# Late attention pairs, layer 1 scaling and layer 0 borders reordered, and unused identity products on TensorE

### Which function is being tuned?

```python
x = L0_attn_x                                     # (4, 1024, 256)
xn = _layernorm(x)
x = x + _L0_attn_ref(xn, ...)                     # selective scan: z gate, W_out
      + _L0_ffn_ref(xn, ...)                      # shared expert (256 -> 512 -> 256)
                                                  # + top 2 of 8 routed experts of the same size
xn = _layernorm(x)
x = x + _L1_attn_ref(xn, ...)                     # 16 heads of 16, ALiBi bias, full softmax
      + _L1_ffn_ref(xn, ...)                      # top 2 of 8 experts (256 -> 1024 -> 256),
                                                  # 160 slots per expert and group
```

### What was edited?

- Layer 0: the token list is finished before the last group's output product, and GpSimd gathers the first two blocks of rows inside that stage.
- The wait for the last routed rows to be stored moves from the end of the routed stage to GpSimd in the shared stage. The shared weights are loaded as one column block and the rest, each with a semaphore of its own.
- Layer 1: the q weights are scaled after tile 16 instead of before tile 0.
- Late pairs: the sums are laid out over 128 partitions instead of 96, and inverted in eight pieces between the maxima of pairs 25 and 26. Broadcast loads are issued one pair later, each after the next pair's maxima have landed.
- `keep_busy` issues 128x128 identity products whose result nobody reads: 16 before the routed rows, 20 in the shared stage, 20 before layer 1's tiles, 4 before each of the first slot tiles, and 4 before each of attention's first 24 score units.

```diff
+def keep_busy(nc, bank, const, count):
+
+    for n in range(count):
+        nc.tensor.matmul(bank[:, 0:P], const["ident"], const["ident"], start=True, stop=True)
...
+            pool.wait_ge(token_ready, 1)
+            for s in range(XN):
+                pool.wait_ge(xn_stored[s], stored(NT // XN - 1))
+            for s in range(2):
+                weights["start"]["gather"](pool, s, s)
...
-                place(g - 1)
-            place(GROUPS - 1)
-            nc.tensor.matmul(ps_table, const["ones"], zeros[:], start=False, stop=True).then_inc(table_done, 1)
+                if g < GROUPS - 1:
+                    place(g - 1)
+                if g == GROUPS - 2:
+                    place(GROUPS - 2)
+                    place(GROUPS - 1)
+                    nc.tensor.matmul(ps_table, const["ones"], zeros[:], start=False, stop=True).then_inc(table_done, 1)
...
-            dve.wait_ge(table_done, 1)
-            step(V.tensor_copy(T[:, 0:2 * NB], ps_table))
-            step(V.scalar_tensor_tensor(route["token"][:, 0:NB], table[:, 1, :], float(P), table[:, 0, :], ALU.mult, ALU.add))
...
+                if g == NC // W - 3:
+                    dve.wait_ge(table_done, 1)
+                    step(V.tensor_copy(T[:, 0:2 * NB], ps_table))
+                    step(V.scalar_tensor_tensor(route["token"][:, 0:NB], table[:, 1, :], float(P), table[:, 0, :], ALU.mult, ALU.add))
+                    dve.sem_inc(token_ready, 1)
...
-            for i in range(IC):
-                for name, sem in (("g", loaded[0]), ("u", loaded[1])):
-                    sp.dma_start(raw[name][:, :, columns(i)], w[name][:, :, columns(i)]).then_inc(sem, 16)
-            sp.dma_start(raw["d"][:], w["d"]).then_inc(loaded[2], 16)
+            for n, cols in enumerate((slice(0, P), slice(P, I0))):
+                for name in ("g", "u"):
+                    sp.dma_start(raw[name][:, :, cols], w[name][:, :, cols]).then_inc(loaded[name][n], 16)
+            sp.dma_start(raw["d"][:], w["d"]).then_inc(down_loaded, 16)
...
             def up(g, s, turn):
+                if isinstance(g, int) and g == 0:
+                    keep_busy(nc, ps[:, 7, :], const, 10)
                 pe.wait_ge(x_low, g + 1)
+                if isinstance(g, int) and g == 0:
+                    keep_busy(nc, ps[:, 7, :], const, 10)
+                    pe.wait_ge(w_low, 1)
...
+            for sem, count in rows_stored:
+                pool.wait_ge(sem, count)
             by_twos(pool, GROUPS, gather)
...
-                for name, parts, sem in (("g", wg, loaded[0]), ("u", wu, loaded[1])):
-                    act.wait_ge(sem, 16 * IC)
+                for name, parts in (("g", wg), ("u", wu)):
+                    if i < 2:
+                        act.wait_ge(loaded[name][i], 16)
                     nc.scalar.copy(parts["high"][:, :, columns(i)], raw[name][:, :, columns(i)]).then_inc(w_high, 1)
-            act.wait_ge(loaded[2], 16)
+            act.wait_ge(down_loaded, 16)
...
+def routed_start(signals, m, route, xn_dram, nc):
+
+    ids = [m.sb(f"row_tokens{s}", [P, 1], I32) for s in range(2)]
+    xg = [m.sb(f"rows{s}", [P, D]) for s in range(2)]
+    ids_ready, gathers, gathered = signals.sem("ids_ready"), signals.sem("gathers"), signals.gather_sems("gathered", 2)
+
+    def gather(pool, i, s):
+        nc.gpsimd.tensor_copy(ids[s][:], route["token"][:, bass.ds(i, 1)]).then_inc(ids_ready, 1)
+        pool.wait_ge(ids_ready, i + 1)
+        pool.sem_inc(gathers, 1)
+        nc.gpsimd.indirect_dma_start(xg[s][:], None, xn_dram, bass.IndirectOffsetOnAxis(ap=ids[s][:, 0:1], axis=0)
+                                     ).then_inc(gathered[s], 16)
+
+    return {"gather": gather, "rows": xg, "gathered": gathered}
...
-            sp.wait_ge(y_stored[0], stored(BLOCKS0 // 2))
-            sp.wait_ge(y_stored[1], stored(BLOCKS0 // 2 - 1))
...
+                w["start"]["gather"](pool, i, s)
+
+            def add_bias(j):
+                nc.gpsimd.tensor_tensor(X[:, bass.ds(j, 1), :].rearrange("p o d -> p (o d)"), X[:, bass.ds(j, 1), :].rearrange("p o d -> p (o d)"),
+                                        bo[:], ALU.add)
+
+            pool.wait_ge(bias_loaded, 16)
+            add_bias(0)
+            with pool.Fori(1, NT) as j:
                 for s in range(2):
                     gather(j * 2 + s, s, j)
-                pool.wait_ge(bias_loaded, 16)
-                nc.gpsimd.tensor_tensor(X[:, bass.ds(j, 1), :].rearrange("p o d -> p (o d)"), X[:, bass.ds(j, 1), :].rearrange("p o d -> p (o d)"),
-                                        bo[:], ALU.add)
+                add_bias(j)
...
+            keep_busy(nc, ps[:, 0, :], const, 16)
             turn_rows(0, 0, 0)
             turn_rows(1, 1, 0)
...
+            keep_busy(nc, ps[:, 7, :], const, 20)
             pipelined(pe, NT, transpose, logits, unroll=XN)
...
-            dve.wait_ge(loaded, 16 * 4)
-            V.tensor_tensor(wqk[:, :, 0:D], wqk[:, :, 0:D], spread(q_unit_row[:], 1, [P, HC, D]), ALU.mult).then_inc(scaled, 1)
-            V.tensor_scalar(bqk[:, 0:HC], bqk[:, 0:HC], q_unit[:, 0:1], None, ALU.mult).then_inc(scaled, 1)
             dve.sem_inc(low_ready, BANKS)
             for i in range(NT):
                 if i + 2 < NT:
                     normalise(i + 2, (i + 2) % XN, (i + 2) // XN)
                 keep_logits(i, i % XN, i // XN)
+                if i == NT // 2:
+                    dve.wait_ge(loaded, 16 * 4)
+                    V.tensor_tensor(wqk[:, :, 0:D], wqk[:, :, 0:D], spread(q_unit_row[:], 1, [P, HC, D]), ALU.mult).then_inc(scaled, 1)
+                    V.tensor_scalar(bqk[:, 0:HC], bqk[:, 0:HC], q_unit[:, 0:1], None, ALU.mult).then_inc(scaled, 1)
...
+        EACH = EARLY * HEADS * SEQ // P
+        sums = m.sb("o_sums", [P, EACH])
+        inverse = m.sb("o_inverse", [P, EACH])
+        all_rows = lambda dram: dram[0:EARLY * HEADS, :].rearrange("h t -> (h t)").rearrange("(p c) -> p c", p=P)
...
-                    sp.dma_start(sums[:], s_dram[0:EARLY * HEADS, :].rearrange("h (a t) -> (h a) t", t=512)).then_inc(sums_loaded, 16)
+                    sp.dma_start(sums[:], all_rows(s_dram)).then_inc(sums_loaded, 16)
                     sp.dma_start(wo[:], w_out).then_inc(wo_loaded, 16)
-                if s == 1:
-                    sp.wait_ge(inverse_ready, 1)
-                    sp.dma_start(r_dram[0:EARLY * HEADS, :].rearrange("h (a t) -> (h a) t", t=512), inverse[:]).then_inc(inverse_stored, 16)
                 if s == 2:
+                    sp.wait_ge(inverse_ready, PIECES)
+                    sp.dma_start(all_rows(r_dram), inverse[:]).then_inc(inverse_stored, 16)
+                if s == 3:
                     sp.wait_ge(inverse_stored, 16)
+                    sp.wait_ge(max_loaded[(s + 1) % 2], (p + 1) // 2 * MAX_LOADS + MAX_LOADS)
                     load_inverse(0)
-                if s == 3:
-                    load_inverse(1)
                 sp.wait_ge(exp_ready, p * SCORES + SCORES + EXP_BASE)
                 load(p + RING, s)
                 store(p, s)
             for s in range(RING - 1):
                 p = PAIRS - RING + s
                 maxima(p + 1, s + 1)
-                if s == 0:
-                    load_inverse(2)
+                if s < 2:
+                    sp.wait_ge(max_loaded[(s + 1) % 2], (p + 1) // 2 * MAX_LOADS + MAX_LOADS)
+                    load_inverse(s + 1)
...
             for u in range(UNITS):
+                keep_busy(nc, ps[:, 6, :], const, 4)
                 first(0, 0, u)
             pe.wait_ge(tables_loaded, TABLES)
             pe.wait_ge(stack_loaded[1], STACK_LOADS)
             for u in range(LEAD):
+                keep_busy(nc, ps[:, 6, :], const, 4)
                 first(1, 1, u)
...
+            def invert(n):
+                if n == 0:
+                    dve.wait_ge(sums_loaded, 16)
+                cols = slice(n * EACH // PIECES, (n + 1) * EACH // PIECES)
+                V.reciprocal(inverse[:, cols], sums[:, cols]).then_inc(inverse_ready, 1)
+
             def body(p, s, more=2):
                 for kb in range(1, QT):
                     maxima(p, s, kb, more)
+                    if isinstance(p, int) and p - EARLY * 8 in (1, 2) and kb >= QT // 2:
+                        invert((p - EARLY * 8 - 1) * QT // 2 + kb - QT // 2)
...
-                if p == EARLY * 8 + 1:
-                    dve.wait_ge(sums_loaded, 16)
-                    V.reciprocal(inverse[:], sums[:]).then_inc(inverse_ready, 1)
...
             def turn_rows(j):
                 for n in range(PB):
+                    if isinstance(j, int) and j == 0:
+                        keep_busy(nc, ps[:, 4, :], const, 4)
```

More of the change, by code:

```diff
@@ L231, in norm_route_and_scan @@
         dest = m.sb(f"dest0", [P, NC])
-        keep = m.sb(f"keep0", [P, NC])
         row_i = m.sb(f"row_i0", [P, NC], I32)
@@ L245, in norm_route_and_scan @@
         first_tables, rest_tables = m.sem("first_tables_loaded"), m.sem("rest_tables_loaded")
```

(32 more changed lines are left out.)

### Where does the old version spend its time?

The page is one execution under the profiler, slowest core; times in us unless marked ns, Lnnn a source line. Parts: engine busy times, 40 slices in busy tenths (PEclk is TensorE's granted clock), DMA queues, the critical chain, the costliest instruction groups (busy, mean ns, idle before and its releaser), DMA issues. The chain is left out here.

```text
span 1789.8 us, 34436 instructions
## 1 busy us (share of the span) xinstructions
PE 1653.4 (92%) x11322; PEld 1005.7 (56%) x11323; DVE 1112.7 (62%) x1603; ACT 864.2 (48%) x1648; POOL 438.0 (24%) x654
## 2 busy tenths in 40 slices
PE   5897999999997899697899789999999999999998
PEld 5564666666664788553799444444444444444435
DVE  5762222222222577686656678888888888887763
ACT  3411222222221333242444068888888888886672
POOL 0002222222221345003640112222222222221220
PEclk9998999999999999799899689999999999998899
DMA  5621111111112222367653253434334334335524
GB/s 178 230 91 30 46 44 45 47 44 44 47 44 59 64 60 70 95 230 261 161 173 127 56 95 82 80 81 80 81 80 80 80 80 80 81 92 96 112 79 147
DMA packets 108628, 167.88 MB, mean 94 GB/s; under 512 B 23012, under 2 KB 72292, under 8 KB 108140
## 3 DMA queue, kind: packets, MB, share of 16 engines
q1 hardware_dynamic: 90588, 132.39, 28.1%
q0 software_dynamic: 10512, 28.72, 6.5%
q10 hardware_dynamic: 7424, 5.35, 0.9%
HBM read 119.45 MB, written 46.42 MB: 93 GB/s over the span
## 5 line engine op out<-in xcount | busy, mean ns | idle before, releaser
L1846 DVE TENSOR_REDUCE top<-ps_attn 128x2 f32<-128x1024 f32 x512 | 602.4, 1220 | 96.6 <-PE ps_attn L1719 58.5
L1830 ACT ACTIVATE prob<-ps_attn 128x512 f32<-128x512 f32 x1024 | 556.2, 595 | 201.7 <-PE ps_attn L1749 145.2
L1742 PE MATMUL ps_attn<-q_stack,k_stack 54*128 54x512 f32 (+3 forms) x1408 | 261.6, 412 | 23.7 <-ACT prob L1830 10.7
L1742 PEld LDWEIGHTS ps_attn<-q_stack,k_stack 54*128 54x128 f32 x1408 | 120.6, 188 | 289.4 <-ACT prob L1830 267.8
L1762 PE MATMUL ps_attn<-prob,v_stage 128*32 128x512 f32 x2048 | 278.6, 617 | 0.0
L1719 PE MATMUL ps_attn<-k_stack,q_stack 52*128 52x512 f32 (+3 forms) x1408 | 218.6, 389 | 18.6 <-DVE top L1846 7.7
L1008 DVE TENSOR_TENSOR hidden<-silu,ps_routed 128x512 f32<-128x512 f32 x71 | 48.8, 688 | 211.7 <-PE ps_routed L929 211.7
L1719 PEld LDWEIGHTS ps_attn<-k_stack,q_stack 52*128 52x128 f32 x1408 | 128.2, 197 | 51.0 <-DVE top L1846 34.3
L1669 POOL TENSOR_SCALAR moe_part<-moe_rows,gate 128x256 f32<-128x256 f32 x64 | 61.3, 963 | 380.4 <-PE ps_attn L1762 363.3
L929 PE MATMUL ps_routed<-wg,rows_t 128*128 x284 | 135.6, 600 | 1.0 <-issue 0.5
L938 PE MATMUL ps_routed<-wd,hidden_t 128*128 x568 | 134.3, 379 | 1.0 <-DVE hidden_t L1013 1.0
(11 more groups left out here) (290 smaller groups left out, 2489.9 us busy)
## 6 DMA issues: line engine op xcount, KB each, us to landing
k_stack<-k_dram SPq DMA_DIRECT2D x192, 128.0 KB
y_rows_dram<-y_rows SPq DMA_DIRECT2D x71, 128.0 KB, 1.7
xn_rows_dram<-xn_stage SPq DMA_DIRECT2D x64, 128.0 KB, 1.7
wi_raw<-in_wi SPq DMA_DIRECT2D x8, 1024.0 KB, 5.3
wo_raw<-in_wo SPq DMA_DIRECT2D x8, 1024.0 KB, 7.8
q_dram<-qk_part SPq DMA_DIRECT2D x16, 512.0 KB, 3.4
k_dram<-qk_part SPq DMA_DIRECT2D x16, 512.0 KB, 3.5
q_stack<-q_dram SPq DMA_DIRECT2D x64, 128.0 KB
```

The costliest lines, as they stand in the source:

```text
L1742: last = T.matmul(ps[:, banks[h], a - half * 512:b - half * 512], ks[s][tile, side, kb * P:(kb + 1) * P].bitcast(F22), qs[s][tile, a:b].bi ...
L1830: nc.scalar.activation(prob[n % PROBS][:, c, :], ps[:, SCORE_BANKS[(4 * n + c) % 3], :], ACT.Exp, scale=UNIT[c % 2]).then_inc(exp_ready, 1)
L1846: V.reduce_max(top[:, half, :, qb], ps[:, 2 * half:2 * half + 2, :], AX.X).then_inc(s1_read, 1)
```

### What were the times without the change?

| | |
|---|---|
| time, median of 3 (lowest to highest) | 1790.65 us (1788.04 to 1792.04) |
| profiled execution: time, span | 1791.6 us, 1789.8 us |
| TensorE busy | 1653.4 us, 92% |
| VectorE, ScalarE, GpSimd busy | 62%, 48%, 24% |
| mean granted TensorE clock | 0.961 |
| granted clock, 140 to 160 us | 0.66 |
| granted clock, 730 to 740, 850 to 860 us | 0.50, 0.50 |
| granted clock, 1010 to 1030 us | 0.50 |
| granted clock, 1620 to 1640, 1660 to 1680 us | 0.66, 0.74 |

### What did the forecast say?

TensorE was taken to set the pace, busy 92% of the span, its stops and half clock being what could be won. Terms: 12 + 6.5 + 4.5 + 5.5 - 1 = 27.5 us, so 1790.65 becomes 1763 us, range 1755 to 1774.

### Did it help?

Run time stayed within half a per cent, up by 0.34%.

The changed kernel takes 1796.08 us (median of 14 runs, 1791.95 to 1799.42) against 1789.55 us for the kernel before (1786.54 to 1796.54): ratio 1.0034, 95% interval 1.0022 to 1.0046. It is slower by about 6.5 us where 27.5 us less were forecast. The profiled execution has a span of 1794.7 us, against 1789.8 us before.

What follows compares the result with a forecast made beforehand.

Steps and rivals of the forecast that it cites:

- four products add about 0.9 until the clock rises: Attention start: at half clock a unit takes TensorE 0.80 us plus 0.4, four products add about 0.9; net +1 us.
- Loads end this stretch: Attention start: the stretch ends on loads, so nothing comes back from the products there; +1 us.
- What a kept clock gives: Shared expert: a kept clock gives 1.5 us; attention start: nothing comes back.
- Late attention pairs: Last pairs: of 14.9 us lost, eight reciprocal pieces and broadcasts issued only after the maxima landed return 12 us.
- Shared stage: Shared expert: one column block and no wait for last stores start it about 5 us earlier, kept clock 1.5: 6.5 us.
- Layer 1: Layer 1 norm: of 13.9 us, 3.8 wait for weights scaled in this place; moving that gives 4.5 us.
- Routed start: Start of routed stage: 6.9 us of waiting for rows, then half clock; the earlier gather gives 5.5 us.
- Capacity experts: Capacity stage: no change, 0 us.
- a way to a slower result: Clock doesn't rise, 24 units stretched 0.6 us each (14 us), border products delay real work: 1800 us; slower 0.02.

### Why was the prediction wrong?

The main cause of the slower kernel is the throw-away work at attention's start. Each of attention's first 24 score units (the products that make one block of scores: 16 units for the first pair of heads, 8 for the second) was given four products. Taken out of the changed kernel, they gave back 11.1 us (1784.96 against 1796.08 us), and added to the kernel before, with nothing else, they cost 12.8 us (1803.36 against 1790.6 us). In the traces attention's start, up to the third load of maxima, grew from 72.35 to 87.05 us, by 14.7 us. This is the largest part of a miss of 32 us between the two traces; the late pairs make 5, the routed start 5, the capacity experts and layer 1 4 each.

- **Step that failed: "four products add about 0.9 until the clock rises", +1 us for attention's start.** A float32 product is two matmuls, and four of them took 2.00 us at half clock and 1.09 us at full. The prediction gives no source for its 0.9; it is near the 1.04 us that four transposes of the same shape, one matmul each, took at half clock. The second half of the step failed with it: the cost does not end when the clock rises. At full clock a unit with products took 1.52 to 1.67 us, where VectorE's reductions allow one each 1.15 us. So TensorE became the bottleneck of the units. Even with 0.9 the forecast did not follow: added to the unit's own 0.80 and 0.4 us it gives 2.1 us at half clock, above 1.15.
- **"Loads end this stretch."** True in the trace before, and wrong as a shield. The stacks of the next pairs are loaded on the same queue behind the first maxima, so maxima that came 13.7 us later moved those loads too; the DMA engines were at 1 to 6% from 1020 to 1040 us. A wait at the end of a stretch hides a delay only if what it waits for does not itself begin after the delayed work.
- **What a kept clock gives: nothing at attention's start, as forecast, and nothing shown elsewhere.** The stretch at attention's start took as long at half clock without products (72.2 us) as before the change (72.35), and with products at full clock from some 5 us after its start it took 83.1 us. Without any products the kernel took 1777.86 us, 18.2 us less than with all. Outside attention they cost 7.1 us of these together; the one stretch that shows it clearly is the one ahead of the slot rows. The 1.5 us forecast for a kept clock in the shared stage is not shown: it took 155.1 us without products and 153.8 to 155.9 us with them.
- **Late attention pairs: 12 us forecast, 7.0 us found.** The direction was right. The steps that had waited on the undivided reciprocal were back at 22.03 us. But moving the broadcast loads behind one pair's maxima put the first of them, with the loads of the next pair, ahead of the following pair's maxima, and one step of 29.9 us in place of 22.03 was left. This step varied: without attention's products the gain was 5.3 us, without any 3.6. With two of the three broadcast loads cut to 16 of 1024 columns, in the kernel without attention's products, the late loss fell from 9.5 us to none and the time by 10.4 us.
- **Shared stage: 6.5 forecast, 5.7 found.** Right within the scatter of some 2 us; without products it gained 4.4 us.
- **Layer 1: 4.5 forecast, 0.8 found.** VectorE's next stop, for the small tables loaded just ahead, had been overlooked: in the changed kernel it still waited 3.4 us for them. And the 40 matmuls of the products held the first transposes back until 734.58, 7.2 us after VectorE had begun on their tiles. With the products out the gain was 2.0 us.
- **Routed start: 5.5 forecast, 0.35 found.** The 32 matmuls ahead of the first transposes took 5.3 us and kept rows waiting that were loaded. Without products the stage ended 3.2 us earlier than before, less than was forecast and, in one trace, hardly more than the scatter of up to 3 us.
- **Capacity experts: 0 forecast, 3.8 lost.** Products ahead of the slot rows delayed the first weights product from 10.06 to 13.89 us after the stage's first load; without them it came after 10.07 us again.

The prediction had named a way to a slower result, with units stretched by products for 14 us and borders filled with them, at 1800 us, and gave slower a chance of 0.02. That is what happened, though the clock did rise in most of the units. The page "TensorE: Matmul & The Clock Gate" of the Trainium skill (Part 1) says that activity releases the throttle. The changed kernel agrees: the clock went from 0.50 to 1.00 after some 15 us of products and units. Being busy was not enough in two others, with transposes or bfloat16 products in the same places, where TensorE did not stop for 45 and 44 us and stayed at 0.50. Whether the activity is worth its price is for the runs to say, and here it was not.

### What carries over to other kernels?

Work whose only purpose is to keep TensorE's clock must be priced by its own records, at half clock, because that is where it runs first, and by the number of matmuls that one call becomes; a transpose of the same shape is no measure of a float32 product. Do not put it inside a loop that another engine paces: there TensorE kept pace at half clock, 7.0 to 8.6 us busy in 10, and the products cost time once its unit was longer than the other engine's. At most put it where TensorE surely waits longer than the work lasts; no gain was shown even there. When large loads are moved out of the way of small urgent ones on the same queue, look at the next urgent ones too.

### What did the runs show of the hardware that was not expected?

- Being busy did not by itself raise TensorE's clock. With transposes before the units TensorE was busy without a stop from 992.95 to 1038.6 us and the granted clock stayed at 0.50 until past 1040 us; with eight bfloat16 products of 128x128 before each unit it was the same from 998.84 to 1042.6 us. With float32 products of two matmuls each it was full after about 15 us in one kernel and about 5 us in another. What in these instructions makes the difference was not tried further.
- Stages of identical code differed between profiled executions. From the first weights product of the capacity stage to attention, the first two executions (the kernel before and the changed one) took 141.4 and 141.2 us, and all six later ones 143.6 to 144.2 us, one of them the code of before; why is open. That is half the size of the total effect. A term of a few microseconds has to be read in its own stretch, and in more than one execution.
